# Scatter pass of a graph kernel: the copy of source numbers into the ring, on GpSimd in place of VectorE

**Trace summary.** How to read it: one execution, slowest core, us unless ns; L and a number is a source line. 1 busy time by engine, 2 the same in 40 slices (tenths; PEclk the granted TensorE clock), 3 DMA queues, 4 the chain that set the end, 5 groups by cost and what they waited for, 6 DMA issues and landing times. The chain is left out here.

```text
span 3059.3 us, 30599 instructions
## 1 busy us (share of the span) xinstructions
PE 1892.4 (62%) x6768; PEld 1395.0 (46%) x6768; DVE 2057.8 (67%) x3765; ACT 1255.3 (41%) x2954; POOL 1831.4 (60%) x1707
## 2 busy tenths in 40 slices
PE   0045565554899966676677767617676776777650
PEld 0033343442677733555555555413455555555530
DVE  5541111110566477999999999776899999999957
ACT  0012333332000135656666656415565666566621
POOL 0337777777000216877777777443887777777715
PEclk9977777777999977888888888758888888888855
DMA  2125454533888224333433333212433333333412
GB/s 65 21 61 121 119 121 120 118 119 87 241 263 267 78 82 115 96 93 90 98 90 96 92 92 95 33 43 83 113 97 96 92 94 96 90 96 91 81 50 78
DMA packets 208684, 311.55 MB, mean 102 GB/s; under 512 B 33553, under 2 KB 167614, under 8 KB 208543
## 3 DMA queue, kind: packets, MB, share of 16 engines
q0 software_dynamic: 64512, 171.82, 21.4%
q1 hardware_dynamic: 144031, 138.16, 18.3%
HBM read 243.69 MB, written 72.63 MB: 103 GB/s over the span
## 5 line engine op out<-in xcount | busy, mean ns | idle before, releaser
L952 POOL DMA_INDIRECT gath<-gather_table,SRCI x880 | 999.4, 1136 | 258.9 <-issue 224.9
L1009 PE MATMUL p_sums<-gath,OH 128*128 128x272 f32 x1760 | 636.1, 522 | 439.5 <-DVE gath L933 436.3
L1009 PEld LDWEIGHTS p_sums<-gath,OH 128*128 128x128 f32 x1760 | 420.7, 251 | 579.9 <-issue 471.9
L525 POOL DMA_INDIRECT rows_by_src<-gath,node x440 | 432.1, 982 | 180.2 <-issue 130.5
L971 PE MATMUL p_expd<-node,OHT 128*128 x1760 | 481.6, 423 | 40.3 <-ACT OHT L1139 38.6
L501 PE MATMUL p_expd<-X,OHT 128*128 x880 | 322.4, 533 | 242.3 <-DVE OHT L488 242.0
L971 PEld LDWEIGHTS p_expd<-node,OHT 128*128 128x128 f32 x1760 | 389.1, 222 | 126.6 <-issue 47.5
L1145 ACT ACTIVATE work<-work 128x1024 f32<-128x1024 f32 x220 | 231.4, 1052 | 363.6 <-DVE work L1027 363.6
L501 PEld LDWEIGHTS p_expd<-X,OHT 128*128 128x128 f32 x880 | 226.2, 268 | 338.2 <-issue 295.3
L491 DVE CAST gath<-SRCI 128x4 f32<-128x4 int32 x110 | 23.5, 214 | 481.9 <-DMA rows_by_src<-gath,node 481.9
L933 POOL TENSOR_TENSOR gath<-gath 128x512 f32<-128x512 f32 x220 | 234.6, 1069 | 185.5 <-ACT gath L1172 182.7
(11 more groups left out here) (238 smaller groups left out, 2211.2 us busy)
## 6 DMA issues: line engine op xcount, KB each, us to landing
gath<-rows_by_src SPq DMA_DIRECT2D x122, 514.0 KB, 4.6
LBC<-local_rows SPq DMA_DIRECT2D x330, 128.0 KB, 3.1
gath<-gather_table,SRCI POOLq DMA_INDIRECT x880, 3.0
rows_by_src<-gath,node POOLq DMA_INDIRECT x440, 3.9
gather_table<-gath SPq DMA_DIRECT2D x50, 132.0 KB, 1.8
node<-gather_table SPq DMA_DIRECT2D x10, 640.0 KB, 7.3
x<-X SPq DMA_DIRECT2D x5, 640.0 KB, 4.0
gath<-x SPq DMA_DIRECT2D x1, 3200.0 KB, 17.2
```

What stands on the lines that cost most here:

```text
L525: pool.indirect_dma_start(sup_d[:, :], bass.IndirectOffsetOnAxis(POSI[:, i:i + 1], 0), U[:, q % 4, g, :], None, bounds_check=EP - 1, oob_i ...
L952: pool.indirect_dma_start(ROWS[:, i % (RING * G), 0:XW], None, tab_d[:, :], bass.IndirectOffsetOnAxis(SRCI[:, i:i + 1], 0)).then_inc(gathe ...
L1009: ins = pe.matmul(sums[g // 2][:, 0:RW], OH[:, a % 2, g, :], slots(a, g, g + 1)[:, 0, :], start=(g % 2 == 0), stop=(g % 2 == 1))
```

**Old kernel.**

| | us |
|---|---|
| median of 3 runs (lowest, highest) | 3059.84 (3056.02, 3061.45) |
| the profiled execution | 3061.08 |
| its span | 3059.3 |
| GpSimd indirect DMA of this pass (L525), 440 instructions, busy | 432.1 |
| VectorE copy of the source numbers (L491), 110 instructions, busy | 23.5 |
| ScalarE scaling (L514), 440 instructions, busy | 172.3 |

**Computes.**

```python
def _L0_gnn_ref(x, edge_row, edge_col, edge_val, W, b):
    gathered = edge_val[:, None] * x[edge_col]
    support = jax.ops.segment_sum(gathered, edge_row, num_segments=N)
    h = jnp.concatenate([x, support], axis=1)
    out = h @ W + b
    return jax.nn.relu(out)
...
edge_index = jnp.stack([src, dst])
x = _layernorm(x + _L0_gnn_ref(x, src, dst, edge_weight, L0_gnn_W, L0_gnn_b), axis=-1)
x = _layernorm(x + _L1_gnn_ref(edge_index, x, ...), axis=-1)
```

**Patch.** The copy of the four source numbers per partition moves from VectorE's program to GpSimd's. There it stands ahead of the four indirect DMAs of its group, behind a wait for the slot of the ring, and GpSimd then waits for the end of its own copy. ScalarE no longer waits for the copy.

```diff
@@ vector
                         dve.tensor_scalar(OHT[:, q % 2, :], LBC[:, q % 4, :], iota_p[:, 0:1], None, ALU.is_equal).then_inc(hot_ready, 1)
-                        if q >= 4:
-                            dve.wait_ge(scattered[q % 4], 64 * (q // 4))
-                        dve.tensor_copy(U[:, q % 4, :, D], SRCI[:, G * q:G * q + G]).then_inc(src_ready, 1)
@@ scalar
                         if q >= 4:
                             act.wait_ge(scattered[q % 4], 64 * (q // 4))
-                        act.wait_ge(src_ready, q + 1)
                         for g in range(G):
@@ gpsimd
                     for q in range(NG):
+                        if q >= 4:
+                            pool.wait_ge(scattered[q % 4], 64 * (q // 4))
+                        pool.tensor_copy(U[:, q % 4, :, D], SRCI[:, G * q:G * q + G]).then_inc(src_ready, 1)
+                        pool.wait_ge(src_ready, q + 1)
                         pool.wait_ge(u_ready, q + 1)
                         pool.nop(nofuse=True)
                         for g in range(G):
```

**Forecast.** GpSimd was taken to bound the scatter pass. Per group, 0.02 us start, 0.15 copy, 0.17 wait and 0.30 ahead of the DMA, less 0.30, gave 0.34 us, 37 us over 110 groups: 3096 us, range 3064 to 3135 us.

**Outcome.** New time over old: 1.0317, so slower.

| | before | after |
|---|---|---|
| median of 8 runs (lowest, highest), us | 3060.39 (3056.02, 3064.90) | 3158.48 (3150.10, 3162.28) |
| ratio to before, 95% interval | | 1.0317 [1.0304, 1.0330] |
| the profiled execution, us | 3061.08 | 3154.16 |
| its span, us | 3059.3 | 3152.4 |
| first to last start of the scatter DMAs (L525), us | 198.5 to 763.5 = 565.0 | 198.1 to 857.5 = 659.4 |

The kernel became slower by 3.2%, about 98 us between the medians. The profiled executions, whose traces are read here, differ by 93.1 us in span, and the scatter pass alone grew by 94.4 us: all of the loss is there.

The account below looks back on a forecast made before the run.

Parts of the forecast that it names:

- What bounds the pass: Scatter pass, 198.5 to 763.5 us: GpSimd sets the pace, its indirect DMAs busy 191.8 us of 500 to 750 us.
- No gain from relieving VectorE and ScalarE: Scatter pass: removing the VectorE cast and ScalarE's wait for it relieves engines with slack; counted as nothing.
- The wait for the ring's slot costs nothing: GpSimd ahead of each copy: old transfers were sent three groups earlier, over 15 us, so the wait is already met.
- The copy without a wait is nearly free: GpSimd between indirect DMAs: a 0.15 us copy, next DMA 0.15 us after it against usual 0.30 us, costs almost nothing.
- The term behind the copy: GpSimd after each group's copy: 0.17 us for its own wait, then the full 0.30 us ahead of the DMA.
- The copy's own length: GpSimd's copy of the source numbers, once per group: 0.15 us assumed, 110 times.
- The 0.02 us counted for the start of each copy: GpSimd, start of each group's copy right behind an indirect DMA: 0.02 us per group.
- The bound that was at hand and was cut short: Upper bound: 0.98 us behind each copy, as at the pass's first DMA; group grows 0.85 us, 94 us in all.
- The rival that was not slower: Scatter pass: copy hides in the 0.30 us gap, DMAs shorten 0.984 to 0.972 us, giving 3057 us; within 0.2% had chance 0.10.

**Why the prediction was wrong: the direction was right, the cost behind the wait was not.**

It forecast slower, 3096 us with a range of 3064 to 3135 us; the kernel took 3158.5 us. The main cause of the measured outcome is the wait for GpSimd's own, just issued copy. GpSimd's sequencer prepares the indirect DMAs ahead of the engine, 11.0 us ahead in the median of the pass before. The copy stands behind all the transfers already queued, so when it ends, and the sequencer may go on, the engine has nothing left to run. That lays open about 0.7 us of DMA preparation in each of 110 groups. A kernel that differs from another only by that wait took 3157.1 us instead of 3075.5 us; with the copy made one group ahead, so that four transfers are still to run when the wait is met, the changed kernel took 3070.0 us.

- **What bounds the pass: right.** The prediction put the pace of the pass on GpSimd, whose indirect DMAs left it idle almost only for issue. In after it is still GpSimd: the pass grew by 94.4 us, where the spans of the whole kernel differ by 93.1 us.
- **No gain from relieving VectorE and ScalarE: right as far as the times show.** With VectorE's copy and ScalarE's wait kept, and a waited-for spare copy on GpSimd, the kernel took 3157.1 us, against 3158.5 us for the change.
- **The wait for the ring's slot costs nothing: right.** In the trace after, the copy starts as soon as the last transfer before it ends.
- **The copy without a wait is nearly free: right.** It takes 0.21 us (0.15 us was assumed), the next transfer follows at 0.17 us and not 0.30 us; a copy that isn't waited for made the kernel 0.42% slower [0.26%, 0.59%], about 13 us.
- **The term behind the copy: mis-sized, and this is the step that failed.** The sum had 0.17 us for the wait and 0.30 us ahead of the DMA, 0.47 us. Measured is 0.87 us. The 0.17 us holds: with a second small copy behind the wait, that copy started 0.16 us after the first had ended. The 0.30 us does not: it was read from transfers that the sequencer had prepared long before, so it is a gap of the engine, not the time in which a transfer is made ready. That takes about 0.7 us when nothing is left to hide it. The term is 0.40 us too small, 110 times, which is 44 us of the error of 62 us.
- **Smaller terms.** The copy's own length adds another 0.06 us per group, 7 us. The four long gaps told of below add 7 us, the busy time of the transfers 2 us (mean 987 ns, against 982 ns before). The 0.02 us counted for the start of each copy, 2 us, did not come. Some 4 us are left of the 62 us; the medians differ by 5 us more than the traced executions. The sum itself was 1 us off: 37 us on 3060 us give 3097 us.
- **The bound that was at hand and was cut short.** The prediction read a start 0.98 us behind ScalarE's last tile, at the first transfer of the pass, and worked 94 us out of it, which is 3154 us; yet the range ended at 3135 us. That first transfer had nothing to hide behind, just like each group's first transfer under the change. It was the measured case of a wait met by an engine with nothing to run, and the sum should have used it.
- **The rival that was not slower.** It had the transfers shorten from 984 to 972 ns once VectorE's copy was gone. They did not.

Four gaps of 2.08 to 2.10 us stand in the trace after ahead of transfers other than a group's first (the first of them at 368.20 us). Against 0.30 us they cost 7 us together, and the kernels with the waited-for spare copy and with the second small copy have them ahead of the same four transfers, 104 transfers apart. The traces of the kernel before, and of the one with the copy one group ahead, have no such gap. Yet the pause itself is in all of them. The MOVEs of two neighbouring transfers of a group, usually 0.54 us apart, are 3.1 us or more apart there. After, and then before, at the same place of the pass:

```profile
L525 POOLq MOVE  x2: 29/29/29, 364.9 to 368.0; - x2
L525 POOLq MOVE  x2: 29/29/29, 332.8 to 335.9; - x2
```

Before, the four pauses are 3.1 to 4.2 us long and cost nothing, as the engine had enough transfers queued. After, they come to light, as the preparation of each group's first transfer does. What makes the sequencer pause was not tried and stays open.

The Trainium skill, "Perfetto Trace Analysis", section "Sequencer Loop", says that a sequencer pushes engine instructions into a queue, where they wait for their semaphores, and works on control instructions itself; its section "DMA Instruction — SWDGE (GPSIMD)" puts the decoding by the sequencer ahead of that queue. The traces agree: the preparation shows in no busy time of the engine, only as 0.87 us of idle time when nothing is ahead of it in the queue. In these kernels the waits for ScalarE and for the copy are such a control instruction: the profile records them as 110 EVENT_SEMAPHORE of the sequencer. What a wait carried by the transfer itself would cost was not tried. The Trainium skill, "DMA: Bandwidth & Descriptors", section "Anatomy of one DMA — SWDGE (gpsimd) path", gives the sequencer's dispatch about 50 ns. The runs here show 0.54 us from one MOVE to the next while the sequencer takes the four transfers of a group, and about 0.7 us ahead of an indirect transfer behind a wait that has just been met (0.87 us less 0.16 us); the measurement decides.

**What to carry to other kernels.**

A short gap between back-to-back instructions of an engine says nothing of what it costs to start one from a standstill: look for the first instruction behind a wait that was met when the engine had nothing to run, and take that number. A stop of the sequencer is harmless while the engine has queued work: here it stopped for ScalarE in 103 of 110 groups before the change and lost nothing. Where an engine that bounds a stage issues indirect DMAs, put work between its own operation and the wait for it. A helper operation moved onto it should run one round ahead, which here cost 9 us where waiting at once cost 98 us.

**What the runs showed of the hardware that was not expected.**

- GpSimd's sequencer takes the instructions of up to about 11 indirect transfers (14.2 us at the last one) before the engine runs them, at 0.54 us each, and hides about 0.7 us of preparation; behind a wait that ends only when the engine's queue is empty this shows as 0.87 us ahead of the first transfer, where the others have 0.30 us.
- The sequencer pauses for 3.1 to 4.2 us in every trace of this case, at the same four places of the pass, 104 transfers apart. With a lead of several transfers this costs nothing; without it, a gap of 2.1 us.
- Within the 0.87 us the engine is free: a second 128x4 copy of 0.19 us in it left the kernel at 3156.8 us, against 3158.5 us without it.
- Behind a small copy, an indirect DMA whose preparation is done starts sooner (0.17 us) than behind another indirect DMA (0.30 us).
